# A fused state-space and feed-forward layer: the nine own token tiles are transposed by DMA, none by TensorE

### What is the reference?

```
x = L0_attn_hidden_states                # (4, 2048, 4096) float32
xn = _layernorm(x, axis=-1)
s = _L0_attn_ref(xn, in_proj_w, conv_w, conv_b, dt_bias, A_log, D, norm_weight, out_proj_w)
g = _silu(_L0_ffn_ref(xn, W, b, A, B, router_W, router_b))
x = x + s * g

def _mamba2(hidden_states, ...):
    proj = hidden_states @ in_proj_w.T               # 4096 -> 18560
    gate, hBC, dt = jnp.split(proj, [INTER, INTER + CONV_DIM], axis=-1)
    ...  # causal convolution of hBC, silu, chunked scan over 128-token chunks
    xg = scan_out * jax.nn.silu(gate)
    ...  # grouped root-mean-square norm
    return normed @ out_proj_w.T                     # 8192 -> 4096
```

### Which lines change?

All nine tiles go through a transposing DMA. SyncE issues the load of tile n + 3 and, right behind it on the same queue, the transposing DMA of tile n. TensorE's 192 transposes and the 24 copies of VectorE and ScalarE are gone. Writing an `xh` buffer again now waits for the landing of the transposing DMA of the tile two before it, and the products wait for the landings of the tiles they read. The hunks that only declare semaphores are left out, as is one wait far behind (a `v_xn` of the last phase) that becomes `pass`.

```diff
@@ -387,17 +387,21 @@
             sp.dma_start(out=ident_sb[:, :], in_=ident).then_inc(d_id, 16)
             sp.dma_start(out=qm_sb[:, :], in_=qmask).then_inc(d_id, 16)
             sp.dma_start(out=xt[2][:, :], in_=x_win[256:384, :]).then_inc(d_x[2], 16)
+            def transposed(ti):
+
+                sp.wait_ge(a_norm, ti + 1)
+                sp.dma_start_transpose(out=xn3[:, :, ti * 128:(ti + 1) * 128], in_=xh[ti % 2][:, :]
+                                       ).then_inc(d_xn[ti], 16)
+
             for ti in range(3, 9):
                 sp.wait_ge(a_norm, ti - 2)
                 sp.dma_start(out=xt[ti % 3][:, :], in_=x_win[ti * 128:(ti + 1) * 128, :]).then_inc(d_x[ti % 3], 16)
+                transposed(ti - 3)
 
             sp.wait_ge(a_norm, 7)
             sp.dma_start(out=xt[0][:, :], in_=x_oth[0:128, :]).then_inc(d_x[0], 16)
-
             for ti in range(6, 9):
-                sp.wait_ge(a_norm, ti + 1)
-                sp.dma_start_transpose(out=xn3[:, :, ti * 128:(ti + 1) * 128], in_=xh[ti % 2][:, :]
-                                       ).then_inc(d_xn[ti - 6], 16)
+                transposed(ti)
             sp.wait_ge(v_scan, 9)
             sp.dma_start(out=scr_acs, in_=acs[:, 128:W]).then_inc(d_acs, 16)
             sp.wait_ge(a_el, 1)
@@ -676,29 +680,17 @@
 
             pe.wait_ge(d_id, 32)
             for ti in range(9):
-                pe.wait_ge(a_norm, ti + 1)
-                for kb in range(4 if ti < 6 else 0):
-                    if ti > 0:
-                        if kb % 2 == 0:
-                            pe.wait_ge(v_xn, 2 * (ti - 1) + kb // 2 + 1)
-                        else:
-                            pe.wait_ge(a_xn, 2 * (ti - 1) + kb // 2 + 1)
-                    pbf = bank[2 + kb][:, :].bitcast(BF16)
-                    for j in range(8):
-                        k = kb * 8 + j
-                        mm = pe.transpose(pbf[:, j * 128:(j + 1) * 128], xh[ti % 2][:, k * 128:(k + 1) * 128],
-                                          ident_sb[:, :])
-                    mm.then_inc(t_tr, 1)
                 if ti > 0:
+                    pe.wait_ge(a_norm, ti + 1)
                     q_sum(ti % 2, ti - 1, ti == 1)
-                if ti == 6:
-                    pe.wait_ge(v_xn, 12)
-                    pe.wait_ge(a_xn, 12)
                 if ti >= 3:
                     si, ci = FIRST_ORDER[ti - 3]
+                    if si == 0:
+                        for j in range(3 * ci, 3 * ci + 3):
+                            pe.wait_ge(d_xn[j], 16)
                     for q in range(4):
                         product(ti - 3, si, *FIRST[si][ci], q)
-            for j in range(3):
+            for j in range(6, 9):
                 pe.wait_ge(d_xn[j], 16)
             for gi in range(6, 9):
                 si, ci = FIRST_ORDER[gi]
@@ -1069,17 +1061,8 @@
                 ve.tensor_scalar(sd[i][:, 2:3], mv[i][:, 0:1], sd[i][:, 1:2], -1.0, ALU.mult, ALU.mult
                                  ).then_inc(v_sd, 1)
 
-            def evict_tile(ti):
-                for kb in (0, 2):
-                    ve.wait_ge(t_tr, 4 * ti + kb + 1)
-                    ve.tensor_copy(xn3[:, kb * 8:(kb + 1) * 8, ti * 128:(ti + 1) * 128],
-                                   bank[2 + kb][:, :].bitcast(BF16).rearrange("p (k t) -> p k t", k=8)
-                                   ).then_inc(v_xn, 1)
-
             for ti in range(9):
                 stats(ti, ti % 2, xt[ti % 3], d_x[ti % 3], 16 * (ti // 3 + 1))
-                if 0 < ti < 7:
-                    evict_tile(ti - 1)
                 factors(ti, ti % 2)
             stats(9, 0, xt[0], d_x[0], 64)
             factors(9, 0)
@@ -1592,23 +1575,14 @@
 
             def normalize(n, i, tile):
                 ac.wait_ge(v_sd, n + 1)
-                if n == 2:
-                    ac.wait_ge(t_tr, 4)
-                elif 2 < n < 9:
+                if 2 < n < 9:
                     ac.wait_ge(t_q, n - 2)
                 elif n >= 9:
                     ac.wait_ge(t_q, (8, 7)[n - 9] if n < 11 else n - 2)
-                if 8 <= n < 11:
-                    ac.wait_ge(d_xn[(0, 2, 1)[n - 8]], 16)
+                if 2 <= n < 11:
+                    ac.wait_ge(d_xn[n - 2 if n < 9 else 17 - n], 16)
                 ac.activation(xh[i][:, :], tile[:, :], AF.Identity, bias=sd[i][:, 2:3], scale=sd[i][:, 1:2]
                               ).then_inc(a_norm, 1)
-
-            def evict_tile(ti):
-                for kb in (1, 3):
-                    ac.wait_ge(t_tr, 4 * ti + kb + 1)
-                    ac.activation(xn3[:, kb * 8:(kb + 1) * 8, ti * 128:(ti + 1) * 128],
-                                  bank[2 + kb][:, :].bitcast(BF16).rearrange("p (k t) -> p k t", k=8), AF.Copy
-                                  ).then_inc(a_xn, 1)
 
             def evict(gi, u, c0, n):
 
```

More of the change, by code:

```diff
@@ L236, in build_nc @@
         d_yg, d_nl = sems("d_yg", 2), sems("d_nl", 2)
-        d_tk, d_tb, d_xn = sems("d_tk", 2), sem("d_tb"), sems("d_xn", 3)
+        d_tk, d_tb, d_xn = sems("d_tk", 2), sem("d_tb"), sems("d_xn", 9)
         d_bfl, d_gst = sem("d_bfl"), sems("d_gst", 4)
@@ L243, in build_nc @@
         a_c = sem("a_c")
-        t_tr, t_q, t_g, t_tab, t_win = sem("t_tr"), sem("t_q"), sem("t_g"), sem("t_tab"), sem("t_win")
+        t_q, t_g, t_tab, t_win = sem("t_q"), sem("t_g"), sem("t_tab"), sem("t_win")
         t_gp, t_rt = sem("t_gp"), sem("t_rt")
         t_st, t_y, t_ss = sem("t_st"), sem("t_y"), sem("t_ss")
-        v_set, v_bn, v_mv, v_rec, v_sd, v_xn = (sem("v_" + n) for n in ("set", "bn", "mv", "rec", "sd", "xn"))
+        v_set, v_bn, v_mv, v_rec, v_sd = (sem("v_" + n) for n in ("set", "bn", "mv", "rec", "sd"))
         v_tap, v_dt, v_scan, v_dec, v_tab, v_win = (sem("v_" + n) for n in ("tap", "dt", "scan", "dec", "tab", "win"))
@@ L252, in build_nc @@
         v_ob = sem("v_ob")
-        a_sqrt, a_norm, a_xn, a_ev, a_conv = (sem("a_" + n) for n in ("sqrt", "norm", "xn", "ev", "conv"))
+        a_sqrt, a_norm, a_ev, a_conv = (sem("a_" + n) for n in ("sqrt", "norm", "ev", "conv"))
         a_acol, a_dt, a_dec, a_el, a_eh, a_rt = (sem("a_" + n) for n in ("acol", "dt", "dec", "el", "eh", "rt"))
@@ L978, in seven @@
                         elif p == 2:
-                            pe.wait_ge(v_xn, 12)
+                            pass
                         elif p % 16 == 2:
```

### What does the profiler show before the change?

How to read it: one execution, slowest core, us unless ns; L and a number is a source line. 1 busy time by engine, 2 the same in 40 slices (tenths; PEclk the granted TensorE clock), 3 DMA queues, 4 the chain that set the end, 5 groups by cost and what they waited for, 6 DMA issues and landing times.

```text
span 3534.7 us, 58201 instructions; the slowest of 8 cores (3515.2 to 3534.7 us)
## 1 busy us (share of the span) xinstructions
PE 3433.8 (97%) x20874; PEld 1833.6 (52%) x20874; DVE 2307.1 (65%) x4076; ACT 1076.6 (30%) x1340; POOL 136.8 (4%) x260
## 2 busy tenths in 40 slices
PE   4899999999999999999999999999999999999999
PEld 3566555555555555555555555544444444444444
DVE  5455567677777777777777777763433766666666
ACT  4333344444444444444444444421111000000000
POOL 1000000000000000000000000000000000000000
PEclk9999999999999999999999999999999999999999
DMA  9789577777777777676777776756557988899885
GB/s 265 139 209 206 131 150 152 151 172 171 168 173 174 174 174 174 170 171 167 173 174 168 170 173 170 174 129 128 107 106 165 215 196 200 194 231 217 198 196 149
DMA packets 306520, 611.72 MB, mean 173 GB/s; under 512 B 119938, under 2 KB 195730, under 8 KB 263730
## 3 DMA queue, kind: packets, MB, share of 16 engines
q0 software_dynamic: 35440, 255.44, 38.8%
q1 hardware_dynamic: 260418, 327.28, 33.3%
q10 hardware_dynamic: 10368, 25.17, 2.1%
HBM read 751.96 MB, written 86.51 MB: 237 GB/s over the span
## 4 chain that ended last, share of the span: by engine, by line
PE 88%; DMA 6%; DVE 2%; ACT 2%; issue 2%; SPq 0%; DVEq 0%; ACTq 0%; POOLq 0%
PE bank L663 55%; PE bank L1026 28%; DMA wr<-w_out_s 1%; PE bank L860 1%; DMA xt<-x_win 1%; PE bank L940 1%; PE bank L843 1%; PE bank L865 1%; ACT xh L1603 1%; DMA ob<-scr_o 1%; DMA ob<-xt_own 1%; DMA xn<-xh 0%; DMA lbc<-scr_acs 0%; DMA xt<-x_oth 0%; DVE bst L1058 0%
## 5 line engine op out<-in xcount | busy, mean ns | idle before, releaser
L663 PE MATMUL bank<-xn,wr 128*128 128x512 bf16 (+7 forms) x11936 | 2115.3, 337 | 9.5 <-ACT hbc L1616 5.8
L663 PEld LDWEIGHTS bank<-xn,wr 128*128 128x128 bf16 x11936 | 1153.9, 98 | 877.2 <-issue 28.3
L1412 DVE TENSOR_TENSOR s<-wr 128x2048 bf16<-128x2048 bf16 x90 | 109.9, 1221 | 386.2 <-PE bank L1031 194.1
L1096 DVE SCALAR_TENSOR_TENSOR cacc<-hbc,convw_sb,cacc 128x1034 f32<-128x1034 f32 (+9 forms) x240 | 315.2, 1313 | 25.4 <-DVE cacc L1096 0.5
L1026 PE MATMUL bank<-x,wr 128*128 128x512 bf16 x1440 | 324.7, 380 | 6.7 <-DVE wr L1412 4.2
L1340 DVE SCALAR_TENSOR_TENSOR stt<-stt,eal,bank 128x64 f32<-128x64 f32 x896 | 211.9, 277 | 48.5 <-DVE stt L1340 0.9
L1026 PEld LDWEIGHTS bank<-x,wr 128*128 128x128 bf16 x1440 | 141.1, 98 | 178.4 <-issue 10.0
L1026 PE MATMUL bank<-px,wr 128*128 128x512 bf16 x960 | 214.3, 381 | 6.0 <-DVE wr L1412 4.1
L1306 DVE TENSOR_SCALAR dd<-lbc,nacs 128x128 f32<-128x128 f32 x1024 | 206.3, 284 | 18.4 <-DMA lbc<-scr_acs 18.4
L1026 PE MATMUL bank<-px,s 128*128 128x512 bf16 x960 | 214.5, 379 | 0.0
L1645 ACT ACT_TABLE_LOAD x72 | 92.4, 1283 | 386.7 <-DVE cacc L1096 368.4
(11 more groups left out here) (157 smaller groups left out, 3076.2 us busy)
## 6 DMA issues: line engine op xcount, KB each, us to landing
wr<-w_in_s POOLq DMA_DIRECT2D x145, 1024.0 KB, 10.6
lbc<-scr_acs SPq DMA_DIRECT2D x64, 1024.0 KB, 11.2
wr<-w_out_s POOLq DMA_DIRECT2D x64, 1024.0 KB, 11.3
wr<-w_ffn_s POOLq DMA_DIRECT2D x32, 1024.0 KB, 10.3
xt<-x_win SPq DMA_DIRECT2D x9, 2048.0 KB, 19.7
xt<-x_oth SPq DMA_DIRECT2D x8, 2048.0 KB, 13.2
gcb<-scr_G SPq DMA_DIRECT2D x64, 256.0 KB, 3.6
gcb<-scr_C SPq DMA_DIRECT2D x64, 256.0 KB, 4.7
```

The costliest lines, as they stand in the source:

```text
L663: mm = pe.matmul(pb[:, 0:n], wr[i % 4][:, k * 128:(k + 1) * 128], xn[:, k * W + c0:k * W + c0 + n], start=(k == 0), stop=(k == 31 and extr ...
L1096: ve.scalar_tensor_tensor(cacc[:, 0:n], src[:, sh + k:sh + k + n], w[:, k:k + 1], cacc[:, 0:n], ALU.mult, ALU.add).then_inc(v_tap, 1)
L1412: ve.tensor_tensor(to, in0, in1, op).then_inc(v_s, 1)
```

### How long did it take before?

| | |
|---|---|
| time, median of 3 | 3534.7 us (3531.49 to 3537.44) |
| the profiled execution's own time | 3536.26 us |
| its span, slowest core (core 3) | 3534.7 us (all cores 3515.2 to 3534.7) |
| PE busy | 3433.8 us (97%) |
| DVE busy | 2307.1 us (65%) |
| ACT busy | 1076.6 us (30%) |
| POOL busy | 136.8 us (4%) |
| chain that ended last | PE 88%, DMA 6%, DVE 2%, ACT 2%, issue 2% |
| PE busy in the first two of 40 slices (88 us each) | 4 tenths, 8 tenths; 9 tenths or more in all others |
| DMA share in the first two slices | 9 tenths, 7 tenths |

### What was expected?

The prediction took DMA, not TensorE, to bound the first 107 us: about 31 us of added transposing DMAs, less 2 or 3 us given back later, made plus 28 us, so 3563 us, range 3549 to 3577 us.

### What happened to the run time?

Change in run time: +0.63%.

The changed kernel is slower. The ratio of its executions to those of the kernel before is 1.0063, with a 95% interval of 1.0039 to 1.0087. The changed kernel took 3558.45, 3559.19 and 3564.95 us; the kernel before took 3531.49 to 3548.59 us, with a median of 3537.4 us. That is about 22 us more.

A forecast was written before the change was run, and what follows sets the result against it.

The forecast's parts named there:

- What bounds the start: First 107 us: bound by DMA, not TensorE (DMA share 1.00 and above from 45 to 105 us); removing 19.8 us of transposes gains nothing.
- The term for the added DMAs: Ahead of tile 6's DMA, on the tile loads' queue: six more transposing DMAs add 6 x 5.1 = about 31 us.
- The rival: Transposing DMAs overlap with loads held back by memory, added work costs nothing: 3530 us; chance 0.07 within 0.2%, 0.03 faster.
- how much is given back later: Behind the last normalization: 2 or 3 us come off the delay for gaps that fill and waits that shrink.

### Why was the prediction right, and which terms were off?

The forecast was 3563 us, 28 us more than 3535; the changed kernel took 3559 us, about 22 us more. The main cause of the slowdown is the one forecast: the first 107 us of the kernel are bound by the 16 DMA engines, and six more transposing DMAs bring the last own tile 27.9 us later, 4.7 us each. Two terms of the sum made the forecast delay about 6 us too long: the added DMAs were priced too high, and what is given back behind them was put too low.

- **What bounds the start.** It was said that DMA, not TensorE, paces the first tiles. That held: the DMA share stays at 1.02 and above from 25 to 125 us in the changed kernel, and TensorE's 19.8 us of transposes were taken away with no gain. Six transposing DMAs added to the kernel before, with nothing removed and no compute engine waiting for them, brought nearly the same delay as the change: the last tile's normalization started 26.5 us later (27.9 with the change, medians of the cores), at 1.0079 of the time. All added DMAs stood on the queue of the loads; whether another queue would have made them cheaper was not tested.
- **The term for the added DMAs.** It was put at 6 x 5.1 = 31 us, with the last normalization to start near 133 and to end near 137 us on core 3. They were at 132.2 and 136.0 us, 29.3 us later; the median of the cores is 27.9 us. The 5.1 us was the time that one DMA held SyncE; as a delay one costs 4.7 us by the whole change, and 4.9 us with three of them alone (tiles 3 to 5; 14.7 us in all). With the other three (tiles 0 to 2) the delay was 21.5 us: there a gap in the DMA engines' work came on top, whose size on core 3 is some 4 to 7 us.
- **The rival.** It was said that the added DMAs might overlap with loads that are held back by the memory; then the time would have been 3530 us. They did not: the delay is 14.7 us with three of them and 27.9 us with six.
- **How the delay comes about.** The prediction gave no course of the delay over the tiles; its sum would suggest 5 us with each. In fact the whole 27.9 us are there at tile 2, the third (62.5 instead of 34.6 us), and the delay is the same at tile 8, the last. The first transposing DMA ran beside four weight slabs, packet for packet, 256 bytes against 8 KB, and held SyncE for 39 us. That looks like the cause and is not: with the slabs spread behind the first four transposing DMAs, tile 2 came 24 us earlier than in the changed kernel and tile 8 3.6 us later, and the time was 1.0077 of the kernel before. Before, the slabs' load time was spread over the tiles up to about 82 us (queue 0 of core 3); in the changed kernel it was paid in one piece at the start. The tiles behind it came every 10.3 to 11.8 us, where before tiles 4 to 6 had come every 12.4 to 13.6 us, and tiles 7 and 8, with the slabs through, every 10.1 to 10.2 us. Within a few us, the sum of work for the DMA engines was what counted.
- **The term that was mis-sized most: how much is given back later.** Two or three us were taken off for gaps that fill and waits that shrink. On core 3 the delay went from 29.3 us at the last tile to 21.9 us at the end, so 7.4 us came back. Averaged over cores 0 to 3 it was 27.8 us at the last tile, 24.8 us at the last of the 240 evictions behind the projections (about 2280 us) and 23.3 us at the end, so 4.5 us came back.

One piece of what came back can be seen. These are ScalarE's lines around its tenth eviction `hbc` on core 3 (start us, us; idle time before, and what ended it), first before:

```profile
170.79 1.28 ACT L1645 ACT_TABLE_LOAD   x1 [18.25 <-DMA btst<-hsT]
172.08 1.25 ACT L1645 ACTIVATE hsT<-cacc,convb_sb 128x1152 bf16<-128x1152 f32 x1
173.24 0.75 ACT L1616 ACTIVATE hbc<-bank 128x259 f32<-128x259 f32 x2
```

and after:

```profile
196.66 1.28 ACT L1617 ACT_TABLE_LOAD   x1 [14.63 <-DMA btst<-hsT]
197.96 1.26 ACT L1617 ACTIVATE hsT<-cacc,convb_sb 128x1152 bf16<-128x1152 f32 x1
199.12 0.37 ACT L1590 ACTIVATE hbc<-bank 128x259 f32<-128x259 f32 x1
```

ScalarE waits for a small transposing DMA in both, 18.25 us before and 14.63 us after, so this point lies only 25.9 us behind, where the evictions ahead of it were 29.5 us behind. TensorE's waits for `hbc` show the same (us in total, times, longest us), before and then after:

```profile
PE bank L663 <- ACT hbc L1616: 5.8, 3, 3.6
```

```profile
PE bank L667 <- ACT hbc L1590: 1.1, 1, 1.1
```

Why ScalarE waited less for that small DMA, and what gave back the rest (on core 3 the evictions of `hbc` were 26.5 us behind from 390 to 636 us and 22.5 us behind from 671 us on), was not tested and stays open.

### What carries over to other kernels?

Before work is moved from a compute engine to the DMA engines, read the DMA share of the very stretch in which it will run. Here, at a share of 1, each added DMA cost about the time that one takes alone (4.7 to 4.9 us of delay for 1 MB; 4.99 to 5.26 us in SyncE's issue), though in one of the kernels no compute engine waited for its landing, and the 19.8 us that TensorE was spared were worth nothing. A single long wait in the changed trace need not be the loss; compare a late landmark (here the last tile) among variants, because a full resource may only have changed the order in which it is paid. A mixed form need not be the mean of both: here transposes of TensorE that stood in program order behind a wait for a DMA opened gaps in the DMA engines' work, which the whole change did not have.

### What did the runs show of the hardware that was not expected?

A transposing DMA holds SyncE in its issue for nearly the whole transfer: 4991 ns for one that landed after 6.7 us, and 39065 ns for one that landed after 41.1 us; loads behind it are not issued meanwhile. Its packets are 256 bytes long, and beside another queue's packets, most of them of 8 KB, it got one packet for one packet (451 and 451 in 20 us), 0.12 MB against 3.30 MB.

With the engines to itself a transposing DMA of the same size moved at one of two rates. On core 3 the last one of the kernel before ran at about 290 GB/s (from 110 to 112 us) and the last one of the changed kernel at about 217 GB/s (from 137.5 to 142 us). What decides between the two was not tested. The Trainium skill, "DMA: Bandwidth & Descriptors", section "Latency and other measured facts", gives 261 GB/s for a transposing DMA with a non-contiguous middle dimension. By that figure 1.05 MB would be an estimated 4.0 us. The trace has neither: by its two rates 1.05 MB is an estimated 3.6 or 4.8 us, and the measured delay of 4.7 to 4.9 us for each added one decides.
